# Pads and the second block table of a mixture-of-experts kernel, moved around the first block loads

**Trace summary.** One profiled execution on the slowest core, in us unless ns is written; L12 is line 12 of the kernel. 1 busy time (PEld: TensorE's weight loads), 2 busy tenths in 40 slices (PEclk: granted clock), 3 DMA queues, 4 the chain that ended last, 5 costly groups with the idle time before them and its releaser, 6 DMA issues. The chain is left out here.

```text
span 1861.2 us, 45215 instructions
## 1 busy us (share of the span) xinstructions
PE 1540.5 (83%) x13769; PEld 1341.6 (72%) x13769; DVE 1172.1 (63%) x3867; ACT 1082.9 (58%) x2756; POOL 813.5 (44%) x672
## 2 busy tenths in 40 slices
PE   7888889989989999989998756750999989899995
PEld 6777778878878878778787535540888778687774
DVE  5455556777777777777777677763555555555553
ACT  1555565877767777777776656660444444444442
POOL 0011111123323333333333424352688888788887
PEclk9999999999999999999999878975999999999998
DMA  3322222333334344334332343334688888888887
GB/s 96 109 75 74 74 76 62 93 110 111 117 104 120 114 119 120 111 106 120 115 99 82 112 149 119 107 110 152 124 139 144 144 141 139 128 144 140 139 142 95
DMA packets 175271, 212.99 MB, mean 114 GB/s; under 512 B 21440, under 2 KB 148544, under 8 KB 174912
## 3 DMA queue, kind: packets, MB, share of 16 engines
q1 hardware_dynamic: 121856, 139.03, 26.3%
q0 software_dynamic: 53184, 71.08, 23.0%
HBM read 100.68 MB, written 109.35 MB: 113 GB/s over the span
## 5 line engine op out<-in xcount | busy, mean ns | idle before, releaser
L1398 POOL DMA_INDIRECT out<-y_all,row_at x284 | 453.5, 1597 | 130.7 <-issue 51.5
L1373 POOL TENSOR_TENSOR k4acc<-k4acc,k 128x256 f32<-128x256 f32 x124 | 98.0, 790 | 653.0 <-ACT k L742 653.0
L1379 POOL DMA_INDIRECT xs_rows<-xrow,slot_u x256 | 260.1, 1016 | 166.8 <-DVE slot_u L1182 90.7
L277 PE MATMUL bank<-w_tok,x_hi 128*128 128x256 f32 x1024 | 306.5, 299 | 16.7 <-DVE m_at L1116 7.2
L279 PE MATMUL bank<-w_tok,x_hi 128*128 128x256 f32 x1024 | 293.1, 286 | 0.0
L278 PE MATMUL bank<-w_tok,x_lo 128*128 128x256 f32 x1024 | 292.8, 286 | 0.0
L843 ACT ACTIVATE g_all<-bank,col 128x256 f32<-128x256 f32 x284 | 119.1, 470 | 207.4 <-PE bank L279 207.4
L277 PEld LDWEIGHTS bank<-w_tok,x_hi 128*128 128x128 f32 x1024 | 199.5, 195 | 22.0 <-issue 15.5
L278 PEld LDWEIGHTS bank<-w_tok,x_lo 128*128 128x128 f32 x1024 | 199.9, 195 | 0.6
L279 PEld LDWEIGHTS bank<-w_tok,x_hi 128*128 128x128 f32 x1024 | 199.2, 194 | 0.0
L277 PE MATMUL bank<-xT_all,w 128*128 128x256 f16 x568 | 156.4, 275 | 23.7 <-issue 22.8
(11 more groups left out here) (226 smaller groups left out, 4580.6 us busy)
## 6 DMA issues: line engine op xcount, KB each, us to landing
x_raw<-x_in SPq DMA_DIRECT2D x128, 288.0 KB, 3.3
xg_all<-xs_rows SPq DMA_DIRECT2D x142, 258.0 KB
h_rows<-h_a SPq DMA_DIRECT2D x128, 128.0 KB, 1.7
h_b<-h_rows SPq DMA_DIRECT2D x128, 128.0 KB, 3.3
out<-h_b SPq DMA_DIRECT2D x128, 128.0 KB, 3.0
xs_rows<-xnT SPq DMA_DIRECT2D x18, 258.0 KB, 2.9
out<-y_all,row_at POOLq DMA_INDIRECT x284
xs_rows<-xrow,slot_u POOLq DMA_INDIRECT x256, 3.0
```

What stands on the lines that cost most here:

```text
L277: eng.matmul(o, hi, w_hi, start=first, stop=False, skip_group_check=free)
L1373: pool.tensor_tensor(k4acc[:, p, :], k4acc[:, p, :], k4[:, t % 2, :], ALU.add).then_inc(k4_added, 1)
L1379: pool.indirect_dma_start(xs_rows[x], bass.IndirectOffsetOnAxis(slot_u[:, t // 4 % 2, t % 4, x:x + 1], 0), xrow[:, t % RING, :].bitcast(F3 ...
L1398: pool.indirect_dma_start(out, bass.IndirectOffsetOnAxis(row_at[:, r, hh:hh + 1], 0), y[r][:, hh * D:hh * D + D], None, compute_op=ALU.add)\
```

**Starting point.**

- time, median of 3: 1866.02 us (1861.36 to 1868.1)
- profiled execution: time, span: 1863.53 us, 1861.2 us
- busy: PE, DVE, ACT, POOL: 83%, 63%, 58%, 44% of the span
- POOL L1398, output scatters: 284 of 1597 ns, 453.5 us
- POOL L1379, scatters into the lists: 256 of 1016 ns, 260.1 us
- pads, DMA xs_rows<-xnT: 18 of 258 KB, 2.9 us to landing

**Reference program.**

```python
h = _L0_tok_ref(x, W)                                  # (4, 4096, 256)
h = h + _L0_attn_ref(_layernorm(h), ...)
h = h + _L0_ffn_ref(_layernorm(h), router_w, w1, b1, w2, b2)

def _moe(tokens, router_w, w1, b1, w2, b2):
    probs = softmax(tokens @ router_w.T)
    rw, re = top_k(probs, 2); rw = rw / max(sum(rw), 1e-12)
    combine = zeros(N, E).at[arange(N)[:, None], re].set(rw)
    out = tokens
    for e in range(E):
        y = gelu(tokens @ w1[e] + b1[e]) @ w2[e] + b2[e]
        out = out + combine[:, e:e + 1] * y
    return out
```

**Modification.** The first list's pads are sent as soon as the counts are there, ahead of the waits for the first table and for the last scatters; the first load waits for that table and those nine pads alone. The second list's pads are sent behind the first three loads. The second table is made in three parts, behind the work of blocks 4, 8 and 12; the loads of the second list wait for it and its pads. In each table the row starts and experts come first and the masks last.

```diff
             def load_block(n):
                 if n == 0:
-                    sp.wait_ge(waits_made, 2)
+                    store_pads(0)
+                    sp.wait_ge(blocks_made, 1)
                     tiles_landed(rows_stored, 32, ALL - RING, ALL)
-                    store_pads(0)
-                    store_pads(1)
+                    sp.wait_ge(pads_stored, 16 * (E + 1))
+                if n == SETS[1][0]:
+                    sp.wait_ge(blocks_made, 2)
                     sp.wait_ge(pads_stored, 32 * (E + 1))
...
                     load_block(1)
                 if n + 2 < NBLOCKS:
                     load_block(n + 2)
+                if n == 0:
+                    store_pads(1)
...
             def slot(n):                       # ScalarE
                 if n == 1:
+                    act.wait_ge(blocks_made, 1)
+                    settled(act)
+                if n == SETS[1][0] + 1:
                     act.wait_ge(blocks_made, 2)
                     settled(act)
...
-            def table(k):
+            def block_counts(k):               # blocks of each expert, and their sums
...
+            def block_rows(k):                 # row_u and blk_e of this list's 71 blocks
...
-                dve.tensor_scalar(blk_e[:, now], b_e[:, now], float(E - 1), None, ALU.min).then_inc(blocks_made, 1)
-                dve.drain()
                 dve.tensor_scalar(row_u[:, now], row0, float(E * CAP - BLOCK), None, ALU.min)
+                dve.tensor_scalar(blk_e[:, now], b_e[:, now], float(E - 1), None, ALU.min)
+                dve.drain().then_inc(blocks_made, 1)
+
+            def block_masks(k):                # mask and spare_u
...
-                dve.wait_ge(spare_in, 16)
+                if k == 0:
+                    dve.wait_ge(spare_in, 16)
                 dve.drain()
                 dve.tensor_tensor(spare_u[:, now, :], invalid, spare[:, now, :], ALU.mult)
-                dve.drain().then_inc(waits_made, 1)
+                dve.drain()
...
                 if n < NBLOCKS:                # VectorE, end of slot(n)
                     gates(n)
+                if n == 4:
+                    block_counts(1)
+                if n == 8:
+                    block_rows(1)
+                if n == 12:
+                    block_masks(1)
...
                     keep_counts(bank[7])
-                    table(0)
-                    table(1)
+                    block_counts(0)
+                    block_rows(0)
+                    block_masks(0)
```

More of the change, by code:

```diff
@@ L261, in build @@
         y_stored = [sem(f"y_stored{n}") for n in range(UC)]
-        tanh_made, gates_made, waits_made = sem("tanh_made"), sem("gates_made"), sem("waits_made")
+        tanh_made, gates_made = sem("tanh_made"), sem("gates_made")
         def all_meet(eng, k):
@@ L1204, in keep_counts @@
                                   region0[:, :].rearrange("p (s e) -> p s e", s=2), ALU.add).then_inc(pads_made, 1)
-            def table(k):
[L1207 to L1216, removed]
-                    dve.drain()
-                    dve.tensor_tensor(ge_by, ge, by.unsqueeze(1).to_broadcast([P, N, E]), ALU.mult)
-                    dve.drain()
-                    dve.tensor_reduce(o, ge_by, AX.X, ALU.add)
+            def block_counts(k):
+                c = cnt[:, k, :]
                 dve.tensor_tensor(adj[:, 1, :], c[:, 1:E + 1], c[:, 0:E], ALU.subtract)
@@ L1233, in table, with per_block @@
                 dve.drain()
-                dve.tensor_tensor(ge, nth.unsqueeze(2).to_broadcast([P, N, E]),
+            N = SETS[0][1]
+            ge, ge_by = [ge_all[:, n, :].rearrange("p (n e) -> p n e", e=E) for n in range(2)]
+            row0, n_valid = [per_block_all[:, n, :] for n in range(2)]
+            def per_block(o, by):
+                dve.drain()
+                dve.tensor_tensor(ge_by, ge, by.unsqueeze(1).to_broadcast([P, N, E]), ALU.mult)
+                dve.drain()
+                dve.tensor_reduce(o, ge_by, AX.X, ALU.add)
+            def block_rows(k):
+                now = slice(k * N, k * N + N)
+                dve.tensor_tensor(ge, iota_b[:, :].unsqueeze(2).to_broadcast([P, N, E]),
                                   cum[:, :].unsqueeze(1).to_broadcast([P, N, E]), ALU.is_ge)
@@ L1237, in table @@
                 dve.drain()
-                dve.scalar_tensor_tensor(out=row0, in0=nth, scalar=float(BLOCK), in1=row0, op0=ALU.mult, op1=ALU.add)
+                dve.scalar_tensor_tensor(out=row0, in0=iota_b[:, :], scalar=float(BLOCK), in1=row0, op0=ALU.mult, op1=ALU.add)
                 dve.tensor_reduce(b_e[:, now], ge, AX.X, ALU.add)
                 dve.drain()
-                dve.tensor_scalar(blk_e[:, now], b_e[:, now], float(E - 1), None, ALU.min).then_inc(blocks_made, 1)
-                dve.drain()
                 dve.tensor_scalar(row_u[:, now], row0, float(E * CAP - BLOCK), None, ALU.min)
+                dve.tensor_scalar(blk_e[:, now], b_e[:, now], float(E - 1), None, ALU.min)
+                dve.drain().then_inc(blocks_made, 1)
+            def block_masks(k):
+                now = slice(k * N, k * N + N)
+                valid, invalid = [ge_all[:, 1, 2 * N * n:2 * N * n + 2 * N].rearrange("p (n h) -> p n h", h=2)
+                                  for n in range(2)]
                 per_block(n_valid, adj[:, 1, :])
                 dve.drain()
-                dve.scalar_tensor_tensor(out=n_valid, in0=n_valid, scalar=c[:, 0:1], in1=row0,
+                dve.scalar_tensor_tensor(out=n_valid, in0=n_valid, scalar=cnt[:, k, 0:1], in1=row0,
                                          op0=ALU.add, op1=ALU.subtract)
```

**Estimate beforehand.** The prediction took the kernel to be bound by one chain between the last scatter and the first block, with the end following GpSimd's output stream. Sum: 1866 - 23 + 3 = 1846 us, range 1841 to 1852.

**Effect.** Run time went down by 0.76%.

The changed kernel took 1853.13 us (median of 5, 1849.37 to 1855.2), the kernel before 1864.34 us (median of 5 in the same comparison, 1861.36 to 1868.1). The ratio is 0.9924, 95% interval 0.9905 to 0.9942: faster by 0.8%, about 14 us (11 to 18 by the interval). By the ratio on record the 1866.02 us of the prediction become 1851.8, at the upper edge of its range, and by the quotient 1854.8, just beyond it; its likeliest value was 1846.

The account below looks back on a forecast made before the run.

Parts of the forecast that it names:

- what is given back: Output stream after the first load: late fourth load and second table's work starve it by an estimated 3 us in all.
- The gain: Between last scatter and first block: first load moves from 1299.44 to about 1276.3 us, 23 us earlier.
- the tables held nothing up: Before the first load: the scatters' landing at about 1276 us ends the wait, no table; first table's rows ready at 1262.38.
- That the end follows the start of the output stream: From first output to kernel end: the end hangs on GpSimd's output stream, so it gains what the first load gains.
- the late fourth load: Behind the second pads on SyncE: issued some 13 us after the first load instead of about 5; within the 3 us.
- the table's pieces: Blocks 4, 8 and 12: roughly 10 us of VectorE work, only a few tenths caught up per block; within the 3 us.
- The fear that pads beside the scatters hold up the scatters: At the last scatters: pads sent beside them delay their landing by about 9 us; within 0.5% was given 0.06.
- The prediction's way to no gain: Landing about 9 us later, table's pieces with late fourth load another 12 us: 1864 us, no change; within 0.5%: 0.06.

**Why the prediction was right about the cause, and short on what is given back.**

**The gain: right, in kind and size.** The prediction let the first block load move forward by 23 us, since 18 pads of 258 KB no longer stand between the last scatter and that load. Measured from the storing of the pads' addresses, the load moved from 43.4 to 20.4 us and the first output of GpSimd from 58.9 to 36.3. With the pads put back in their old place and only the table's move kept, the ratio to the kernel before was 1.0009 (0.9993 to 1.0024): the gain of the change is that of the pads. A small slip does not enter the sum: the second pads' 1287.00 to 1295.85 us are 8.9 us and not 9.4. The other claim, that the tables held nothing up, is right to one microsecond: without the second table ahead of it the first load came 1.0 us earlier.

**That the end follows the start of the output stream: right.** GpSimd's stream of output scatters ran 546.3 us from the first output to the end before the change. With the second pads sent one by one behind the later loads and the second table made ahead of the blocks, the stream started 23.1 us earlier, ran 546.2 us, and the kernel took 0.9879 of the time before, 22.6 us less (19.6 to 25.8). Nothing downstream took a part of it that these runs could show.

**What is given back: the step that failed.** The prediction gave 3 us for the late fourth load and the table's pieces together. The profile after shows 8.4 us of gaps in the output stream: 3.4 before block 1's output, 2.6 and 2.4 around blocks 8 and 12. That is the main cause of the outcome: the pads' way off the seam brought 22.6 us, and 8.4 were lost again by starving GpSimd in the first fifteen blocks. 22.6 - 8.4 = 14.2 us, where the ratio says 14 (11 to 18) and the profiled runs from the pads' addresses to the end 13.2; that the first two agree to a tenth is luck. The missing 1.1 us stand in the wait at the change from the first list to the second, 4.17 us instead of 3.06, and that wait was between 3.17 and 4.82 in six more kernels, so that the 1.1 may be chance. The 20 us that the prediction forecast lie outside the interval, and the size of this term is why.

*The fourth load* was seen to come 13 us behind the first (13.8 measured), but not who waits for it. TensorE works in order: in its fourth slot it transposes block 3 first, and then does block 2's first product and block 1's second. TensorE's timeline of the kernel after (L621 are the transposes, L653 the last of each half of a second product):

```profile
1298.43 0.61 PE L621 MATMUL bank<-ident,xg_all 128*128 128x128 f16 x8 [2.85 <-DMA xg_all<-xs_rows]
1301.39 0.27 PE L653 MATMUL bank<-row,first 128*128 x1
1302.15 0.27 PE L653 MATMUL bank<-row,first 128*128 x1
```

So the output of block 1, a block long loaded, waited for block 3's load, and GpSimd for it: the gap of 3.70 us. With the nine pads spread behind loads 3 to 11 that gap was gone, and the kernel took 0.9903 of the time before instead of 0.9924; the intervals of the two overlap, so it is the trace that shows it.

*The table's pieces* cost 5.0 us at blocks 8 and 12, and nothing at block 4. VectorE's and TensorE's timelines of the kernel after, at block 8:

```profile
1325.11 0.19 DVE L1248 TENSOR_SCALAR blk_e<-b_e 128x71 uint32<-128x71 f32 x1
1325.49 0.69 DVE L1275 COPY xT_all<-bank 128x1024 f16<-128x1024 f16 x1 [0.18 <-issue]
...
1326.24 0.62 PE L621 MATMUL bank<-ident,xg_all 128*128 128x128 f16 x8 [2.40 <-DVE xT_all L1275]
```

The piece holds up VectorE's copy of the next transposed block by about 4 us, and TensorE waits 2.40 us for it. Then comes what no term of the sum had: its clock. The windows behind that pause:

```profile
1324.00:1326.00 2.00, 0.00 (x0) 0.00 (x0) 1.71 (x5) 0.72 (x2) 1.70 (x2) 1.00 1.08 191
1326.00:1328.00 2.00, 1.52 (x16) 1.10 (x17) 1.85 (x7) 0.00 (x0) 1.70 (x2) 0.95 0.71 87
1328.00:1330.00 2.00, 2.00 (x11) 1.45 (x10) 0.31 (x1) 0.60 (x2) 1.69 (x2) 0.50 0.68 62
1330.00:1332.00 2.00, 2.00 (x18) 1.59 (x17) 1.53 (x5) 0.48 (x3) 0.59 (x1) 0.70 1.02 203
```

The clock falls from 2.4 to 1.2 GHz (1.00 to 0.50) for about 3.4 us, in which TensorE does 11 matmuls in 2 us instead of 21 to 25. What the clock is worth shows in three more kernels whose pause at block 8 was the same 2.35 us: with the clock at 0.50 behind it the gap in the stream was 2.35 us (all pads beside the scatters) and 2.08 (all pads in their old place), with the clock at 1.00 (the second pads spread) 0.64. And in this last kernel, at block 12, the clock did fall, and there a shorter pause of 2.01 us left a gap of 2.32. These are the windows behind the pauses: all pads beside the scatters, all pads in their old place, and the second pads spread at block 8 and at block 12:

```profile
1328.00:1330.00 2.00, 2.00 (x11) 1.45 (x10) 0.31 (x1) 0.00 (x0) 1.70 (x2) 0.50 0.82 95
1342.00:1344.00 2.00, 1.60 (x12) 1.07 (x10) 1.63 (x5) 0.00 (x0) 1.70 (x2) 0.50 0.69 72
1324.00:1326.00 2.00, 2.00 (x20) 1.77 (x19) 0.60 (x2) 0.89 (x3) 1.56 (x2) 1.00 0.99 156
1340.00:1342.00 2.00, 2.00 (x12) 1.39 (x10) 0.42 (x1) 0.00 (x0) 1.69 (x2) 0.50 0.69 69
```

The pause of 2.35 us alone was nearly covered by TensorE's lead; the halved clock was not. By an estimate, 3.4 us at half the clock cost 1.7 us of TensorE's work, and 1.7 us separate the gaps of 2.35 and 0.64. What made the clock stay in that one case is open, and no run changed the clock alone. With the second table made ahead of the blocks, in VectorE's idle time at the seam, both gaps were gone, and the kernel took 0.9896.

**The fear that pads beside the scatters hold up the scatters: hardly for nine, but for eighteen.** The prediction's way to no gain was that pads beside the last scatters delay their landing by about 9 us. With the first nine pads beside them, the first load was issued 3.5 us behind the end of the last scatter's issue; with no pad beside them, the first pad went out 3.3 us behind it in the kernel before (1273.21 to 1276.50) and 2.7 us with the table alone moved. With all eighteen pads there it took 8.2 us, the first load 6.1 us to reach TensorE instead of 3.0, and the kernel 0.9939 of the time before. Two kernels without any gap, both with the second table ahead of the blocks, show the price clear of noise, each by its ratio to the kernel before: with all eighteen pads beside the scatters the first output came 42.9 us behind the pads' addresses and the ratio was 0.9920 (0.9902 to 0.9938), with the second nine spread it was 35.8 us and 0.9879 (0.9862 to 0.9895). So the price that the prediction put on the other side exists for eighteen pads, and with nine the change pays under 1 us of it.

**What stays open.** The first phase ended between 1254.73 and 1261.03 us in eight traces, a spread of nearly half the gain. The one trace of the kernel before stands at 1256.00, six of the seven others behind it. Whether that is all chance or in a small part the change's cost was not settled, and its source was not looked for.

**What to carry to other kernels.**

When a transfer is moved off a seam, look at both sides of the place that it moves to: here nine stores went between two loads, and an in-order engine carried the lateness of one load to the output of a block loaded long before. Work that is put "in between" on an engine with idle time should go where nobody waits for that engine (the idle stretch at the seam, one store a slot), not in one piece into a full pipeline. To see whether a gain was paid back, measure the head start where it arises and then add up the idle times of the engine that sets the end.

**What the runs showed of the hardware.**

TensorE's clock fell to 1.2 GHz behind pauses of 2.00 to 2.40 us in seven of the eight pauses that the table's pieces made in four kernels, and stayed at 2.4 GHz behind one of 2.35 us; it also stayed behind a wait of 2.85 us for a load, and fell behind one of 3.17. The length of the pause alone did not decide it here.

A 258 KB load on SyncE's queue reached TensorE in 3.0 us with the DMA engines 0.47 busy, and in 6.1 us behind the eighteen pads, with their share at 1.10 and 249 GB/s in that stretch.

GpSimd's 284 output scatters took 450.5 to 454.0 us together in eight traces. What came on top of them besides the gaps, the distances of 0.30 us and the end of the kernel, was 90.2 to 90.6 us.
